# Reordered first loads, four output banks and earlier W2 sums in a transformer-block kernel

**Trace summary.** The page is one execution under the profiler, slowest core; times in us unless marked ns, Lnnn a source line. Parts: engine busy times, 40 slices in busy tenths (PEclk is TensorE's granted clock), DMA queues, the critical chain, the costliest instruction groups (busy, mean ns, idle before and its releaser), DMA issues.

```text
span 2732.2 us, 34495 instructions
## 1 busy us (share of the span) xinstructions
PE 2630.3 (96%) x12424; PEld 2171.1 (79%) x12424; DVE 1647.3 (60%) x2810; ACT 1247.4 (46%) x2251; POOL 1272.8 (47%) x802
## 2 busy tenths in 40 slices
PE   3999999998999999999889999999999899999999
PEld 1787888877888888888777888888887688888887
DVE  4454455437777777777665544454534866677776
ACT  2333333337666666666433333333333544444443
POOL 2333334459777777777455544454544220011110
PEclk7999999999999999999999999999999999999999
DMA  5977888843333333333256546554565687777775
GB/s 179 224 182 154 176 185 186 171 131 93 113 110 114 112 112 113 108 110 115 90 196 220 185 170 226 198 192 166 209 246 206 210 280 250 240 245 248 256 254 173
DMA packets 260970, 488.08 MB, mean 179 GB/s; under 512 B 45744, under 2 KB 82864, under 8 KB 260800
## 3 DMA queue, kind: packets, MB, share of 16 engines
q1 hardware_dynamic: 260800, 485.89, 58.2%
HBM read 284.35 MB, written 201.46 MB: 178 GB/s over the span
## 4 chain that ended last, share of the span: by engine, by line
PE 83%; DVE 7%; POOL 3%; DMA 2%; ACT 2%; issue 1%; SPq 1%; DVEq 0%; ACTq 0%; POOLq 0%
PE banks L335 27%; PE banks L337 26%; PE banks L336 26%; PE banks L774 3%; DVE banks L1310 2%; DVE pT_lo L1327 1%; DMA ln_stats<-mean_rstd 1%; POOL probs L1597 1%; ACT pT_hi L1005 1%; DVE oT_lo L1337 1%; PE banks L697 1%; POOL w_s L1655 0%; POOL w L1655 0%; DMA qk_rows<-qk_stage 0%; DVE x_group L1410 0%
## 5 line engine op out<-in xcount | busy, mean ns | idle before, releaser
L1597 POOL TENSOR_SCALAR probs<-probs,inv_sum 128x512 f32<-128x512 f32 (+6 forms) x256 | 436.9, 1713 | 164.4 <-DVE inv_sum L1317 161.9
L1113 ACT ACTIVATE operand_hi<-operand 128x512 fp32r<-128x512 f32 x448 | 281.0, 632 | 323.5 <-PE banks L337 279.3
L1446 DVE TENSOR_TENSOR operand_lo<-operand,operand_hi 128x512 fp32r<-128x512 f32 x448 | 328.6, 754 | 162.2 <-ACT operand_hi L1113 159.2
L335 PE MATMUL banks<-h2T_hi,w_hi 128*128 128x512 f32 x1024 | 399.0, 390 | 2.1 <-DVE h2T_lo L1418 1.8
L337 PE MATMUL banks<-h2T_hi,w_lo 128*128 128x512 f32 x1024 | 399.1, 390 | 0.0
L336 PE MATMUL banks<-h2T_lo,w_hi 128*128 128x512 f32 x1024 | 399.1, 390 | 0.0
L335 PE MATMUL banks<-operand_hi,w_combo_hi 128*128 128x512 f32 x896 | 351.2, 392 | 14.7 <-DVE operand_lo L1446 14.4
L336 PE MATMUL banks<-operand_lo,w_combo_hi 128*128 128x512 f32 x896 | 349.6, 390 | 0.0
L337 PE MATMUL banks<-operand_hi,w_combo_lo 128*128 128x512 f32 x896 | 349.6, 390 | 0.0
L1090 ACT ACTIVATE a_stage<-banks,b_columns 128x512 f32<-128x512 f32 x256 | 173.1, 683 | 261.2 <-PE banks L337 246.7
L1327 DVE TENSOR_TENSOR pT_lo<-banks,pT_hi 128x512 fp32r<-128x512 f32 (+3 forms) x384 | 212.7, 554 | 114.1 <-ACT pT_hi L1005 114.0
(11 more groups left out here) (143 smaller groups left out, 5598.4 us busy)
## 6 DMA issues: line engine op xcount, KB each, us to landing
operand<-a_operands SPq DMA_DIRECT2D x224, 512.0 KB, 4.9
a_operands<-a_stage SPq DMA_DIRECT2D x64, 1024.0 KB, 4.7
a_operands<-a_stage SPq DMA_DIRECT2D x64, 768.0 KB, 3.5
qk_rows<-qk_stage SPq DMA_DIRECT2D x128, 256.0 KB, 4.1
xn<-in_x SPq DMA_DIRECT2D x16, 1024.0 KB, 6.1
xt<-in_xT SPq DMA_DIRECT2D x16, 1024.0 KB, 8.1
v_rows<-v_stage SPq DMA_DIRECT2D x64, 256.0 KB, 4.1
x_res<-in_xT SPq DMA_DIRECT2D x64, 256.0 KB, 2.6
```

Of the source, the lines that this page charges most:

```text
L335: pe.matmul(out, a_hi, b_hi, start=start, stop=False)
L1113: act.activation(op_hi[step % RINGS][:], operand[:, r % 4, step % 2, :], ACT.Copy).then_inc(op_hi_done, 1)
L1446: dve.tensor_tensor(op_lo[step % RINGS][:], operand[:, step // 2 % 4, step % 2, :], op_hi[step % RINGS][:].bitcast(F32), ALU.subtract).the ...
L1597: pool.tensor_scalar(p, p, inv_sum[:, g % 2, i:i + 1], None, ALU.mult).then_inc(norm_done, 1)
```

**Timings so far.**

| what | value |
|---|---|
| time, median of 3 runs | 2737.14 us (2732.99 to 2740.53) |
| time of the profiled execution | 2733.99 us |
| span of the profiled execution | 2732.2 us |
| TensorE busy | 2630.3 us, 96% of the span |
| DVE / ACT / POOL busy | 60% / 46% / 47% |
| DMA queue q1 | 485.89 MB, 58.2% of 16 engines' span |
| TensorE waits for hT_lo | 30.6 us, 2 times, longest 29.8 |
| TensorE waits for wmod | 15.6 us, once |
| TensorE waits for pT_lo (attention) | 20.4 us, 47 times, longest 2.7 |
| TensorE waits for operand_lo (down) | 14.4 us, 5 times, longest 7.2 |
| TensorE waits for x_res (unit 63) | 7.1 us, once |

**Task.**

```python
mod = (silu(c) @ wmod).reshape(8, 6, 1, 512)
sa, ca, ga, sb, cb, gb = (mod[:, i] for i in range(6))      # ga, gb: magnitude at least 0.25
h = layernorm(x) * (1 + ca) + sa
q, k, v = per head h @ wq, h @ wk, h @ wv                   # rotary on half of q and k, both / sqrt(128)
x = x + ga * (causal_softmax(q k^T) v, heads joined) @ wo
h = layernorm(x) * (1 + cb) + sb
x = x + gb * (relu(h @ W1 + b1) @ W2 + b2)
```

**Change tried.** At the start, xn is loaded ahead of c; the qkv weights are loaded by three transfers of 1 MB instead of twelve of 256 KB; the first of them is issued after the store of the statistics, the other two after the load of the statistics, and the second chunk's xn after all of these and the rotary tables. ScalarE splits the first weight ahead of the modulation and the second after the first chunk's rows; VectorE's list is reordered to match. The last four output units get banks 7, 6, 4 and 5 of their own, and VectorE takes their residuals two after each half of the second layernorm's split. The sums s1 and s2 move on GpSimd from behind the last up batch to its steps 19 and 23, s2 in another place of memory, with waits that this place needs.

```diff
@@ PLACE
-    ... "s1_f32": 115, "s2_f32": 123, "operands": 131, ...
+    ... "s1_f32": 115, "s2_f32": 99, "operands": 131, ...
@@ build
+        y_ps = [bank(7), bank(6), bank(4), bank(5)]
@@ sync
+            def load_weights(j):
+                sp.dma_start(weight_stage[:, j], t["wqkv"][j].rearrange("(k p) n -> p k n", p=P)).then_inc(weights_in[j], 16)
...
+            load_xn(0)
             for kb in range(KB):
                 sp.dma_start(c_cols[:, kb, :], ...)
-            load_xn(0)
             load_wmod(0)
             sp.dma_start(ident[:], t["ident"]).then_inc(ident_in, 16)
             load_xt(0)
-            for j in range(3):
-                for kb in range(KB):
-                    sp.dma_start(weight_stage[:, j, kb, :], t["wqkv"][j, kb * P:(kb + 1) * P, :]).then_inc(weights_in[j], 16)
             store_stats(0)
+            load_weights(0)
             load_stats(0)
-            load_xn(1)
+            load_weights(1)
+            load_weights(2)
             sp.dma_start(cos[:], t["cos"]).then_inc(tables_in, 16)
             sp.dma_start(sin[:], t["sin"]).then_inc(tables_in, 16)
+            load_xn(1)
             load_xt(1)
             load_xn(2)
@@ tensor
                     if n == 0:
-                        pe.wait_ge(weights_lo, 2)
+                        pe.wait_ge(weights_lo, 1)
...
+                if n == 0 and s == 6:
+                    pe.wait_ge(weights_lo, 2)
...
+                if 2 <= f < 4:
+                    pe.wait_ge(x1_done, 8 * B)
...
-            for u in range(8 * B - 4, 8 * B):
+            pe.wait_ge(pT_lo_done, SLOTS * HEADS)
+            for n, u in enumerate(range(8 * B - 4, 8 * B)):
                 for h in range(H):
-                    output(u, h, 1 - u % 2, 2 * HEADS, u - 1 if u > 8 * B - 4 else u)
+                    output(u, h, y_ps[n], 2 * HEADS, 8 * B - 4)
@@ scalar
+            weights_high(0)
             modulation(0)
-            weights_high(0)
-            weights_high(1)
             for kb in range(KB):
                 normalised(0, kb)
+            weights_high(1)
             weights_high(2)
...
                                 act.wait_ge(s3_made, quarter + 1)
+                                if quarter == 0:
+                                    act.wait_ge(combo_lo_made, 3)
+                                    act.wait_ge(s4_made, 4)
@@ vector
-            modulation(0)
             for kb in range(KB):
                 centre(0, kb)
             weights_low(0)
-            weights_low(1)
+            modulation(0)
             for kb in range(KB):
                 hT_low(0, kb)
+            weights_low(1)
             for i in range(TILES):
                 statistics(1, i)
...
-            for u in range(8 * B - 4, 8 * B):
-                residual(u, 1 - u % 2)
-                f = u - (8 * B - 4)
-                if f < 2:
-                    for m in range(KB):
-                        affine(f, m)
-                    for m in range(KB):
-                        h2T_low(f, m)
+            for f in range(2):
+                for m in range(KB):
+                    affine(f, m)
+                for m in range(KB):
+                    h2T_low(f, m)
+                for n in range(2 * f, 2 * f + 2):
+                    residual(8 * B - 4 + n, y_ps[n])
@@ gpsimd
+            def w2_sums(step):
+                if step == 19:
+                    pool.wait_ge(a_done, STEPS * (B - 1) + 16)
+                    for j in (2, 3):
+                        pool.wait_ge(w2_in[j], 16)
+                    quarters(s1_f32, w2_f32[2], w2_f32[3], ALU.add, s1_made)
+                if step == 23:
+                    pool.wait_ge(s1_made, 4)
+                    pool.wait_ge(w2_in[0], 16)
+                    quarters(s2_f32, s1_f32, w2_f32[0], ALU.subtract, s2_made)
...
+                    if b + 1 == B:
+                        w2_sums(step)
-            pool.wait_ge(a_done, STEPS * B)
-            for j in (2, 3):
-                pool.wait_ge(w2_in[j], 16)
-            quarters(s1_f32, w2_f32[2], w2_f32[3], ALU.add, s1_made)
-            pool.wait_ge(s1_made, 4)
-            quarters(s2_f32, s1_f32, w2_f32[0], ALU.subtract, s2_made)
             pool.wait_ge(s2_made, 4)
             pool.wait_ge(combo_lo_made, 2)
             quarters(w2_f32[0], w2_f32[0], w2_f32[2], ALU.subtract, s3_made)
             quarters(w2_f32[1], w2_f32[1], s2_f32, ALU.subtract, s4_made)
             for b in range(B):
                 bias(b)
```

More of the change, by code:

```diff
@@ L791, in attend, with output @@
                       pT_hi[:, c % 2, c0:], pT_lo[:, c % 2, c0:], j == 0, j == 4 * group + 3).then_inc(pv_done, 1)
-            def output(u, h, bank_, groups, units):
+            def output(u, h, out_ps, groups, units):
                 b, j = divmod(u, 8)
@@ L801, in output @@
                         pe.wait_ge(x1_done, units)
-                ins = three(pe, o_ps[bank_], wo_hi[:, h, m * P:(m + 1) * P], wo_lo[:, h, m * P:(m + 1) * P],
+                ins = three(pe, out_ps, wo_hi[:, h, m * P:(m + 1) * P], wo_lo[:, h, m * P:(m + 1) * P],
                             oT_hi[b % 2][:, h, c * CW:(c + 1) * CW], oT_lo[b % 2][:, h, c * CW:(c + 1) * CW],
@@ L858, in parts @@
                     g = slot // SLOTS
-                    output(u, h, bank_, 2 * (g - 1) + 1 if bank_ == 1 else 2 * g, u if u > 8 * (B - 1) else u - 1)
+                    output(u, h, o_ps[bank_], 2 * (g - 1) + 1 if bank_ == 1 else 2 * g, u if u > 8 * (B - 1) else u - 1)
             modulation(0)
@@ L922, in weights_high @@
                 hi = wv_hi[:] if j == 2 else wqk_hi[:, :, j * D:(j + 1) * D]
-                act.wait_ge(weights_in[j], 16 * KB)
+                act.wait_ge(weights_in[j], 16)
                 act.activation(hi, weight_stage[:, j], ACT.Copy, scale=1.0 / DH if j == 0 else 1.0).then_inc(weights_hi, 1)
@@ L1338, in attended_low, with residual @@
                                   ALU.subtract).then_inc(oT_lo_done, 1)
-            def residual(u, bank_):
+            def residual(u, out_ps):
                 b, j = divmod(u, 8)
@@ L1344, in residual @@
                 dve.wait_ge(res_in[u % RES], 16 * (u // RES + 1))
-                dve.scalar_tensor_tensor(out=res[:, u % RES, :], in0=o_ps[bank_], scalar=column(GA, m, b),
+                dve.scalar_tensor_tensor(out=res[:, u % RES, :], in0=out_ps, scalar=column(GA, m, b),
                                          in1=res[:, u % RES, :], op0=ALU.mult, op1=ALU.add).then_inc(x1_done, 1)
@@ L1353, in slot_work @@
                 if unit and unit[1] == 0:
-                    residual(*unit)
+                    residual(unit[0], o_ps[unit[1]])
                 found = scores_at(slot)
```

**After the run.** Change in run time: -0.19%.

The changed kernel took 2730.84 us (median of 19 runs, 2725.79 to 2732.78) against 2735.36 us for the kernel before (19 runs); the ratio is 0.9981 with a 95% interval of 0.9974 to 0.9988. It is faster by about 5 us where 15 were forecast. Its profiled execution took 2731.92 us, with a span of 2730.1 us; that is 2.1 us less than the profiled execution before (2733.99), so this pair of traces shows less of the gain than the medians do.

What follows compares the result with a forecast made beforehand. TensorE is busy for 96% of the span with the number of matmuls unchanged, so only its waits at three seams can shrink: 10 + 0.5 + 4.5 = 15 us, giving 2722 us, range 2712 to 2730.

Steps and rivals of the forecast that it cites:

- 10 us at the start: Start, first projection's 29.8 us wait: rows 9 us earlier, 3 us more behind them, perhaps 2 us handed back; net 10 us.
- 0.5 between attention and up: Seam into up: TensorE's 7.1 us wait for unit 63 goes, but the wait moves to the first two up steps; net 0.5 us.
- 4.5 between up and down: Seam into down: s1 and s2, 13.5 us, leave the chain; x_out load at about 2125 becomes the limit; net 4.5 us.
- the hand-back: Start: third weight split later and second chunk's xn last may hand back 2 us in the first chunk.
- the late xn of the second chunk: Strongest rival: it holds VectorE, first chunk's banks free 15 us late, W1 late, ending near 2739 us; slower: 0.02.
- The terms of the first chunk: Start: statistics' store issued at about 14 us, landing near 25, rows behind 1 MB of weights near 30, 9 us earlier.
- The stretch behind the rows: Start, behind the first chunk's rows: one 3.3 us weight subtraction leaves VectorE's list ahead of hT_lo, 3 us more.

**Why the prediction was wrong.**

The prediction said 2722 us, 15 us less than before, from three seams: 10 us at the start, 0.5 between attention and up, 4.5 between up and down. Measured were 2730.84 us, 4.5 less by the medians and 5.2 by the ratio of 0.9981. The sign was right, the size was not, and the time lies just outside the range. In the traced pair 2.1 us of the 15 were there at the end: 3.2 of the 10 at the start, 1.2 lost inside attention (1 us of it at a lower granted clock, by bad luck), -1.6 in place of 0.5 at the seam into up, and 1.7 of the 4.5 at the seam into down.

**The main cause: the start gave back most of its gain.** The prediction had said that the first chunk's row statistics would come back 9 us earlier, that TensorE would start 12 us earlier, and that "2 us in the first chunk" might be handed back. TensorE did start 9.2 us earlier (47.85 instead of 57.05 us), but in the second chunk only 3.2 us of that were left (3.2 to 7.3 over four executions with this start). The step that failed is the hand-back: 6.0 us in the profiled execution (3.3 to 6.6 over the four), not 2, and in the second chunk, not the first. The change made the first chunk's statistics early and left the second chunk's behind other work: its store went out only 4.7 us earlier, because VectorE took its bn_stats after the split of the second weight and GpSimd its deviation after the 4.9 us split of the third. That store then took 11.1 us to land while the DMA engines were 6% busy. Behind it, in SyncE's one list, stood the next statistics and the stores of the first chunk, and behind those statistics the first chunk's stores crawled (33 GB/s from 82 to 88 us). A store slot came free at 90.5 us; TensorE waited 1.6 and 3.1 us, where it had waited 0.8 before, and ran some seven matmuls at half clock. With the second chunk's statistics alone brought forward, the kernel took 2721.99 us (0.9946 of before, 0.9931 to 0.9961), and 11.5 us stood in the second chunk; with only the 2 MB of wmod moved behind these stores, it took 2726.69 us (0.9961). Both lie on the same path, and the first opens it.

The prediction named the late xn of the second chunk, but as something that holds VectorE and so the PSUM banks. VectorE was not held: it did the first rotary products at 54.3 us, and TensorE had no wait in the first chunk. What bound was the second chunk's statistics' way over DRAM and the queue behind them.

**The terms of the first chunk.** The store of the first statistics was put at 14 us, landing 25, rows at 30; it was issued at 15.1, landed at 26.2, and the rows were used at 33.4, 5.7 us earlier than before and not 9. Their load, behind 1 MB of weights (in place at 32.1 us), took 7.1 us where the prediction had left 5. The stretch behind the rows was shortened by 3.5 us, against 3 forecast.

**Attention to up.** The prediction had the 7.1 us wait move "from unit 63 to the first two up steps", and that is what happened, with 3.4 and 3.1 us. What its 0.5 us left out is the clock: the granted clock went to half behind both waits (0.66 and 0.50 over the next 5 and 6 us), where one wait cost that once. With the old banks put back the kernel took 2724.76 us, 0.9969 of the kernel before in the same rounds, against 0.9981 with the own banks; the intervals touch. With the own banks kept and W1's part made ready in time it took 2734.10 (0.9991), as the load of the next group of x1 then became the wait. So the step was right in kind, and its size more likely about -2 us than 0.5.

**Up to down.** The prediction took the sums s1 and s2 out of the chain and made the x_out load the next limit. It put that load at 2125; it landed at 2125.2, with bias and add of 2.2 and 3.1 us behind it, as forecast, and part of the wait stayed. TensorE resumed 3.6 us earlier by the clock of the trace, 3.2 more than at the end of up, and 1.7 us of it stood in the third product (1.2 to 3.7 over five executions), not 4.5: the wait itself had grown to 8.7 us, and more half-speed matmuls came behind it. With the x_out load issued 10 us earlier the kernel took 2725.56 us (0.9955).

With all three limits moved (second statistics, wmod, x_out), the time was 2715.14 us, 0.9936 of before: the gain was there to be had, and at the start and at the seam into down it was held back by the next transfer, not by the matmuls. For the seam into up no run shows a gain.

**What to carry to other kernels.**

When a start-up is made shorter, follow the second round of the same work too: what was moved behind the first chunk is ahead of the second one, and a ring of store slots hands the delay back to TensorE a chunk later. A small scattered store to DRAM that others wait for has a price in time, not in bytes (about 11 us for 4 KB here), so it should be issued as early as its data allow, with nothing in front of it in its engine's list and no store that is needed soon behind it. And one wait that is cut into two shorter ones need not be cheaper, since each may be followed by a stretch at half clock.

**What the runs showed of the hardware.**

Four stores of 128 x 2 f32 to DRAM, 1 KB each in elements of 4 bytes, took 9.8 to 11.5 us from the first issue to the landing of the last in a nearly idle queue (the second chunk's, in the eight traces of this case; 57.01 to 68.13 in the changed kernel, 61.68 to 72.83 before), longer than loads of 1 MB at their median in this kernel (5.9 us for xn). The Trainium skill, page "DMA: Bandwidth & Descriptors", section "Specifications", states that transfers under 512 B fall below line rate because a read-modify-write is done for them. No run here shows whether that is what takes these 11 us. The trace does show that it is not the moving of the pieces: the last 4-byte packet stood 7.0 to 8.8 us ahead of the landing in all eight.

Behind the third chunk's scattered store, with the queue full, many packets of 2 KB, 0.08 us each at their median, took 1 to 5 us for some 6 us on end in the changed kernel, and the DMA share stayed at 0.86 while 33 GB/s were moved (82 to 88 us; with the statistics early 45 GB/s from 73 to 79). A high share was no sign of bytes moved.

In the changed kernel, matmuls of 512 columns started 0.43 us apart behind the waits that ended at 91.21, 1374.29, 1382.05 and 2131.29 us (3.1, 3.4, 3.1 and 8.7 us long) and 0.23 us apart once the clock was back; behind the wait of 1.6 us at 85.05 they kept 0.23. The length of one wait alone does not tell: with W1's rounding moved, a wait of 3.0 us that ended at 91.29 was followed by 0.23 us, and with the statistics early one of 2.3 us, ended at 1373.74, by 0.43 us after the first four.
